# Token routing in one block ahead of the shared steps, scatter rows loaded by buffer, and the first expert pairs transposed ahead of the last shared down projection

## The chip, the cores and the metric

The kernel runs on one core of a Trainium2 chip. The metric is the device time of one execution in microseconds (us), as the median of several executions. The engines are named as in the profile: PE (TensorE, matrix products; PEld is its weight load), DVE (VectorE), ACT (ScalarE), POOL (GpSimd, here the sender of indirect DMAs) and SP (SyncE, here the queue of all other DMAs). Each engine runs its own instructions in order and waits on semaphores that others raise.

## The reference, cut to what matters

One transformer layer on x of 8 batches x 512 tokens x 256: layer norm, causal attention with 16 heads, residual; then layer norm, a mixture of experts and a shared gated feed-forward, residual. The second half is the part that matters here:

```python
shared = silu(x @ shared_w_gate.T) * (x @ shared_w_up.T) @ shared_w_down.T     # 704 wide
shared = shared * sigmoid(x @ shared_gate_w.T)
probs = softmax(x @ gate_w.T)                     # 16 experts
rw, sel = top_k(probs, 2); rw = rw / rw.sum(-1)   # two experts for each token
g, h = split(einsum('nd,edf->nef', x, w_gate_up)) # 128 wide each
expert_out = einsum('nef,efd,ne->nd', silu(g) * h, w_down, combine)
x = x + expert_out + shared
```

All products are made in three matmuls each, from a high and a low part of both factors (`exact_product`, lines 191 to 193), so every factor is split first: ACT writes the high part, DVE the rest (`..._hi`, `..._lo`).

## The kernel before

The program is two blocks, attention (lines 196 to 808, not touched) and the feed-forward part, `build_ffn`. The latter has three stages.

First half: batches 0 to 3 of the shared feed-forward, one after the other (`first_half`, `shared`). A batch is an **up pass** on PE (six blocks, the loop over j; 66 matmuls of 512 columns), with ACT's silu, DVE's product h and the split of h for each block; then PE transposes the next batch's x; then a **down pass** (72 matmuls of 256 columns); then DVE adds the result onto x1 (line 1305) and SP stores it. Beside the shared steps run:

- **Routing** in batch 0. Attention has left the gate logits and the top two experts of every token. DVE's `choices` marks them; PE's `ranks` counts, in two matmuls, how many earlier tokens took the same expert; the seven steps of `routing(j)` on DVE turn this into a slot for each token and choice, one step behind each block j of the up pass. `weights` and `experts_of_tiles` follow it.
- **The scatter** on POOL: with the slots, each row of normalised x (tile `srow`, two buffers, a batch each) is written to its two slots in `xg_dram` by indirect DMAs, 8 for a batch, 64 in all (line 1079). SP loads the rows of batch b when the scatters of batch b - 2 have landed (`rows_of`).
- **The experts' weights**: SP loads 16 experts into `stage` (two buffers), ACT and DVE split them into `ex`. An expert's load waits for DVE's split of the expert two before it (`w_split`); 5, 5 and 6 of them belong to batches 1, 2 and 3.

Tiles: 40 pairs of tiles of 128 slots, four pairs for each turn of a loop (`four_pairs`). SP loads a pair into `xg`, which is the memory of `srow`, PE transposes it (`transpose_x`), ACT and DVE split it (`split_x`, `lower_x`), PE multiplies by the experts, and the results go to `yg_dram`. The first two pairs are taken ahead of the loop, in `tiles()` of each engine.

Second half: batches 4 to 7 of the shared feed-forward, while POOL gathers the expert results (line 1091) and DVE adds them.

The order on each engine is the order in which the code is written. On SP, which does all plain loads and stores in one queue, it is for a batch:

```python
            load_x1(b)
            for e in range(EXPERTS_FROM[b], EXPERTS_FROM[b + 1]):
                if e >= 2:
                    sp.wait_ge(w_split, e - 1)
                sp.dma_start(stage[:, e % 2, :], experts[e]).then_inc(stage_in[e % 2], 16)
                if e % 2 and e // 2 < B - 2:
                    rows_of(e // 2 + 2)
            sp.wait_ge(y_done, TB * (b + 1))
```

Of the kernel before, what the change touches and what calls it, by code (L numbers as in the profile page):

```python
# [828 lines left out]
SLOTS = MOE_TILES * P  # L829
FIRST = 4  # L830
PARITY = B // 2
EXPERTS_FROM = [0, 0, 5, 10, 16]
TILES_BESIDE = {4: (0, 1, 1, 1, 1, 1, 2), 5: (1, 1, 1, 1, 1, 1, 1), 6: (1, 1, 1, 1, 1, 1, 1), 7: (1, 1, 1, 1, 1, 1, 1)}
assert sum(sum(v) for v in TILES_BESIDE.values()) == NT - TB
# [19 lines left out]
def build_ffn(nc, ctx, stacks, projected, w_lo, logits_all, top, index, slots, experts_of_four, weight, gate, x1_dram, xn2_dram, xg_dram, yg_dram, y1_dram,  # L854
# [110 lines left out]
    def _(sp):  # L965
# [3 lines left out]
        def load_x1(b):  # L969
            sp.wait_ge(x1_left, 16 * b)  # L970
            sp.dma_start(x1[:, :, :], item(x1_v, b)).then_inc(x1_in, 16)
# [11 lines left out]
        def first_half(b, more):  # L983
            load_next_xn(b, more)
            if b == 0:
                sp.wait_ge(slots_ready, 1)
            load_x1(b)
            for e in range(EXPERTS_FROM[b], EXPERTS_FROM[b + 1]):
                if e >= 2:
                    sp.wait_ge(w_split, e - 1)  # L990
                sp.dma_start(stage[:, e % 2, :], experts[e]).then_inc(stage_in[e % 2], 16)
                if e % 2 and e // 2 < B - 2:
                    rows_of(e // 2 + 2)
            sp.wait_ge(y_done, TB * (b + 1))
            sp.dma_start(item(y1_v, b), x1[:, :, :]).then_inc(x1_left, 16)

# [15 lines left out]
            store_pair(q + FOUR - 1, FOUR - 1)  # L1012

        def tiles():
            for par in range(2):
                sp.wait_ge(scattered[par], SCATTERS * PARITY)
            for n in range(FOUR):
                load_pair(n, n)
            sp.wait_ge(xT_ready, DK * FIRST)
            load_xn(FIRST)  # L1020
            fours_loop(sp, four_pairs)
            for n in range(FOUR):
                sp.wait_ge(moe_out[n], 4 * TILE_PAIRS)
# [71 lines left out]
    def _(act):  # L1095
# [5 lines left out]
        def shared(b, more, beside=None):  # L1101

            for j in range(FT + 1):
                n = b * FT + j
                if j < FT:
                    act.wait_ge(up_ready, n + 1)
                    act.wait_ge(h_done, n - 1 if j else n)
                    act.activation(silu[0:width(j), j % 2, :], ps[0:width(j), 2 + 2 * (j % 2), :], ACT.Silu).then_inc(silu_done, 1)  # L1108
                if j > 0:
                    act.wait_ge(h_done, n)  # L1110
                    if j == 1:
                        act.wait_ge(down_ready, b * 2)
                    act.activation(h_hi[0:width(j - 1), j - 1, :], h[0:width(j - 1), (j - 1) % 2, :], ACT.Copy).then_inc(h_hi_done, 1)
                if beside and j >= 1:
                    beside(j - 1)
            if more:
                split_xT(b + 1)

        def first_half(b, more):
            def split_expert(i):  # L1120
# [44 lines left out]

        def tiles():
            act.wait_ge(x1_left, 16 * FIRST)
            for par in range(2):
                split_x(par, par)
            fours_loop(act, four_pairs)  # L1170

        act.wait_ge(args_ready, 2)
# [4 lines left out]
    def _(dve):  # L1177
# [81 lines left out]
                dve.wait_ge(xT_hi_done, b * DK + (k + 1))  # L1259
                dve.tensor_tensor(out=xT_lo[:, k, :], in0=ps[:, k, :], in1=xT_hi[:, k, :].bitcast(f32), op=ALU.subtract).then_inc(xT_split, 1)  # L1260

        def routing(j):
            if j == 0:
                places_in_expert()
            elif j == 1:
                sums()
            elif j == 2:
                differences()
            elif j == 3:
                tiles_of_experts()  # L1270
            elif j == 4:
                slots_of_tokens()
            elif j == 5:
                chosen_slots()
            elif j == 6:
                slots_as_numbers()

        def shared(b, more, beside):

            for j in range(FT + 1):  # L1280
# [10 lines left out]
                                      in1=h_hi[0:width(j - 1), j - 1, :].bitcast(f32), op=ALU.subtract).then_inc(h_split, 1)  # L1291
                if j >= 1:
                    beside(j - 1)
                if b == 0:
                    routing(j)
            if b == 0:
                weights()
                experts_of_tiles()
            if more:
                split_xT(b + 1)  # L1300
            beside(FT)
            dve.wait_ge(x1_in, 16 * (b + 1))
            for t in range(TB):
# [60 lines left out]
                split_xT(FIRST)  # L1364

        def tiles():
            for par in range(2):
                lower_x(par, par)
            fours_loop(dve, four_pairs)

        def second_half(b, more):
# [20 lines left out]
        def start(b):  # L1392
            if b == 0:
                exponents()
            split_xT(b)
            if b == 0:
                choices()

        two_halves(start, first_half, tiles, second_half)

# [1 line left out]
    def _(pe):  # L1402
# [17 lines left out]
            pe.matmul(ps[:, COUNT_BANK, :], ones[:, :], flat, start=True, stop=True).then_inc(counts_ready, 1)  # L1420

        def shared(b, more):
            pe.wait_ge(xT_split, (b + 1) * DK)
            for j in range(FT):
                pe.wait_ge(h_done, b * FT + max(j - 1, 0))
# [4 lines left out]
                        last = exact_product(pe, ps[:, 2 + 2 * (j % 2) + i, :], (up_hi[:, at], up_lo[:, at]), (xT_hi[:, k, :], xT_lo[:, k, :]),  # L1430
                                             start=k == 0, stop=k == DK - 1)
                last.then_inc(up_ready, 1)
                if b == 0 and j == 0:
                    ranks()
            if b == 0:
                pe.wait_ge(counts_left, 1)
                pe.wait_ge(routing_steps, RANK_READ)
            if more:
                transpose_xn(b + 1)
            pe.wait_ge(y_done, b * TB)  # L1440
            if b == FIRST:
                pe.wait_ge(m_y, TILE_PAIRS)
# [73 lines left out]
            project_down(q + 3, 3, others[1])  # L1516

        def tiles():
            pe.wait_ge(xT_split, FIRST * DK)
            for par in range(2):  # L1520
                transpose_x(par, par)
            pe.wait_ge(h_done, FIRST * FT)
            pe.wait_ge(y_done, FIRST * TB)
            pe.wait_ge(w_split, E)
            pe.wait_ge(routed, 1)
            fours_loop(pe, four_pairs)
            pe.wait_ge(m_h, TILE_PAIRS)
            pe.wait_ge(m_hT_split, TILE_PAIRS)
# [60 lines left out]
```

## Time and profile before

| | us |
|---|---|
| median of 3 runs (lowest, highest) | 953.23 (950.98, 960.45) |
| the profiled execution | 953.44 |
| its span, first to last instruction | 951.7 |
| PE busy | 770.1 (81% of the span) |
| DVE, ACT, POOL busy | 525.0, 402.3, 356.3 |

PE's busy time counts matmuls from the first to the modelled end, so a busy PE may still run at the lower of its two clocks. A row of the timeline gives start, duration, engine, line, operation, output and inputs; in brackets stands the idle time of that engine just ahead and what ended it. "issue" is idle time in which the profile shows nothing that was waited for, "remote" a signal whose sender it doesn't name.

### The profile page before, as it was taken

To read this page: it belongs to the slowest core of one execution; us is meant where nothing else is said; L and a number is where in the kernel's file an instruction comes from. 1 tells how busy PE (TensorE), PEld (TensorE's weight loads), DVE (VectorE), ACT (ScalarE), POOL (GpSimd) and SP (SyncE) were. 2 spreads that over 40 slices of the span, in tenths; PEclk is the share of its full clock that TensorE was granted. 3 is DMA by queue.
4 is the path that set the end of the run, shared out by engine and by line. 5 is a ranking of instruction groups with operands and counts; after the bars stand their busy time and mean duration, and the time that the engine had idled before them with its cause. 6 is when DMAs were issued, how large, how long until landed. Compare 5 with 4: busy or idle time off the path is not lost. (4 is left out here: it accounts for less than half of the span.)

```text
span 951.7 us, 16359 instructions
## 1 busy us (share of the span) xinstructions
PE 770.1 (81%) x5617; PEld 583.3 (61%) x5619; DVE 525.0 (55%) x1158; ACT 402.3 (42%) x777; POOL 356.3 (37%) x658
## 2 busy tenths in 40 slices
PE   2588999999999999988759679488999993117997
PEld 2355665656566666655348568278999983116886
DVE  5467676768777676665047445153444443101677
ACT  3145565566556465555423134044565641000332
POOL 3215282736546282527320764630000037770000
PEclk9789999999999999988779879797999996556999
DMA  4776573838465665711140747465555554432333
GB/s 133 266 288 200 206 259 138 288 112 301 165 228 176 232 211 186 238 54 61 38 134 11 248 143 238 146 194 180 170 167 171 167 179 124 127 105 86 107 124 110
DMA packets 102500, 159.67 MB, mean 168 GB/s; under 512 B 7712, under 2 KB 78368, under 8 KB 98208
## 3 DMA queue, kind: packets, MB, share of 16 engines
q1 hardware_dynamic: 96288, 141.99, 44.5%
q0 software_dynamic: 6144, 16.79, 5.3%
q8 instruction: 41, 0.67, 0.3%
q14 instruction: 27, 0.22, 0.1%
HBM read 86.66 MB, written 71.83 MB: 167 GB/s over the span
## 5 line engine op out<-in xcount | busy, mean ns | idle before, releaser
L609 DVE TENSOR_REDUCE neg_max<-ps_w 128x1 f32<-128x512 f32 (+3 forms) x352 | 201.0, 632 | 66.5 <-PE ps_w L711 66.4
L546 ACT ACTIVATE probs<-ps_w 128x512 f32<-128x512 f32 x320 | 167.5, 610 | 30.6 <-PE ps_w L724 29.7
L408 POOL TENSOR_TENSOR pool_scratch<-minus_half 1x1 f32<-1x1 f32 x190 | 35.1, 185 | 260.1 <-ACT probs L546 221.2
L1091 POOL DMA_INDIRECT ex<-yg_dram,slots x64 | 61.5, 961 | 159.2 <-DMA yg_dram<-y 139.9
L1108 ACT ACTIVATE silu<-ps_f 128x512 f32<-128x512 f32 (+1 forms) x48 | 28.5, 597 | 197.9 <-PE ps_f L193 139.3
L191 PE MATMUL ps_f<-stacks 128*128 128x512 f32 x176 | 75.4, 429 | 24.4 <-DVE h L1287 12.5
L1079 POOL DMA_INDIRECT xg_dram<-srow,slots x64 | 67.2, 1050 | 72.4 <-DVE slots L1242 27.4
L438 POOL TENSOR_SCALAR_AFFINE_SELECT probs<-probs 128x256 f32<-128x256 f32 (+1 forms) x224 | 94.1, 431 | 0.0
L735 PE MATMUL ps_w<-probs,v_aug 128*32 128x512 f32 (+3 forms) x1024 | 81.0, 459 | 5.9 <-POOL probs L438 5.8
L192 PE MATMUL ps_f<-w_lo,h_hi 128*128 128x256 f32 (+1 forms) x192 | 56.3, 293 | 26.4 <-issue 26.4
L191 PE MATMUL ps_f<-stacks,h_hi 128*128 128x256 f32 (+1 forms) x192 | 57.7, 300 | 21.7 <-issue 21.7
L1287 DVE TENSOR_TENSOR h<-ps_f,silu 128x512 f32<-128x512 f32 (+1 forms) x48 | 33.1, 691 | 74.0 <-ACT silu L1108 50.9
L192 PE MATMUL ps_f<-xT_lo_f,stacks 128*128 128x512 f32 x176 | 73.6, 418 | 0.2 <-issue 0.2
L193 PE MATMUL ps_f<-stacks 128*128 128x512 f32 x176 | 72.8, 414 | 0.3 <-issue 0.3
L193 PE MATMUL ps_f<-stacks,h_lo 128*128 128x256 f32 (+1 forms) x192 | 56.6, 295 | 19.5 <-issue 19.4
L735 PEld LDWEIGHTS ps_w<-probs,v_aug 128*32 128x32 f32 x1024 | 32.6, 114 | 51.8 <-issue 35.7
L711 PE MATMUL ps_w<-mask,ident 128*128 128x128 bf16 (+2 forms) x352 | 59.6, 252 | 0.0
L191 PEld LDWEIGHTS ps_f<-stacks 128*128 128x128 f32 x176 | 35.6, 202 | 35.9 <-DVE h L1287 13.0
L554 ACT ACTIVATE o_raw<-ps_w 128x512 f32<-128x512 f32 x32 | 19.1, 598 | 86.0 <-PE ps_w L735 86.0
L706 PE MATMUL ps_w<-stacks 64*128 64x256 f32 (+3 forms) x256 | 40.3, 360 | 17.9 <-DMA stacks<-qk_dram 11.1
L192 PEld LDWEIGHTS ps_f<-w_lo,h_hi 128*128 128x128 f32 (+1 forms) x192 | 38.8, 202 | 24.7 <-issue 24.6
L193 PEld LDWEIGHTS ps_f<-stacks,h_lo 128*128 128x128 f32 (+1 forms) x192 | 38.9, 203 | 24.5 <-issue 24.5
(166 smaller groups left out, 1842.9 us busy)
## 6 DMA issues: line engine op xcount, KB each, us to landing
qk_dram<-projected SPq DMA_DIRECT2D x96, 256.0 KB, 3.9
stacks<-qk_dram SPq DMA_DIRECT2D x16, 1024.0 KB, 5.9
xg_dram<-zeros SPq DMA_DIRECT2D x20, 512.0 KB, 10.6
srow<-xg_dram SPq DMA_DIRECT2D x40, 256.0 KB, 2.8
q_st<-qk_dram SPq DMA_DIRECT2D x8, 1024.0 KB, 4.8
k_st<-qk_dram SPq DMA_DIRECT2D x8, 1024.0 KB, 8.3
projected<-experts SPq DMA_DIRECT2D x16, 384.0 KB
yg_dram<-projected SPq DMA_DIRECT2D x20, 256.0 KB, 2.2
```

Source lines behind the costliest of these rows:

```text
L191: pe.matmul(out, s_hi, m_hi, start=start, stop=False)
L192: pe.matmul(out, s_hi, m_lo, start=False, stop=False)
L193: return pe.matmul(out, s_lo, m_hi, start=False, stop=stop)
L408: ticks = Ticks(pool, pool_ticks, lambda: pool.tensor_tensor(out=pool_scratch[:, 0:1], in0=minus_half[0:1, 0:1], in1=minus_half[0:1, 0:1], ...
L438: masked = pool.affine_select(out=diagonal, in_=diagonal, compare_op=ALU.is_ge, fill=0.0, base=0, pattern=[[0, number], [1, P]], channel_m ...
L546: act.activation(probs[:, g, p * PAIR + half * BANK:p * PAIR + (half + 1) * BANK], ps_w[:, plan.bank(kind, which, half), :], ACT.Exp).then ...
L609: dve.tensor_reduce(out=neg_max[u][:, qt, first:first + len(heads)], in_=bank[:, 0:len(heads) * width].rearrange("p (h n) -> p h n", h=len ...
L706: pe.matmul(outs[half][:, i * width:(i + 1) * width], q_st[u][b % 2][rows, slot, qt * P:(qt + 1) * P], k_st[u][b % 2][rows, slot, 0:width] ...
L711: pe.matmul(blocks, ident16[:, :], mask16[:, :].unsqueeze(1).to_broadcast([P, len(heads), P]), start=False, stop=True)\
L735: made = pe.matmul(out[hh * STRIP:(hh + 1) * STRIP, kt * P:S], v_aug[b % 2][:, kt, group * GH + hh, :], probs[:, g, pair * PAIR + col:pair ...
L1079: pool.indirect_dma_start(out=xg_rows, out_offset=bass.IndirectOffsetOnAxis(ap=slots[:, c, n:n + 1], axis=0), in_=srow[:, b % 2, t, :], in ...
L1091: pool.indirect_dma_start(out=back[:, m, c, :], out_offset=None, in_=yg_rows, in_offset=bass.IndirectOffsetOnAxis(ap=slots[:, c, m:m + 1], ...
```

## The change

Four things move; no instruction of work is added or left out.

- DVE makes `choices` ahead of the split of batch 0's x, and then all seven routing steps in one go, ahead of the first h of batch 0; PE makes `ranks` ahead of batch 0's up pass. In every batch of the first half DVE splits the next batch's x ahead of `weights` and `experts_of_tiles` (which are only in batch 0).
- SP loads the rows of batch 2 already in batch 0, and those of batches 3 to 7 behind experts 1, 3, 4, 6 and 8 (before: 2 to 7 behind experts 1, 3, 5, 7, 9 and 11).
- SP waits for all scatters and loads the first four pairs behind the last expert of batch 3, ahead of that batch's store (before: behind the store).
- PE transposes the first two pairs between batch 3's up and down passes, and ACT and DVE split them there (before: in `tiles()`, behind that batch).

```diff
+ROWS_BEHIND = [1, 3, 4, 6, 8]
@@ SP, first_half
             load_x1(b)
+            if b == 0:
+                rows_of(2)
             for e in range(EXPERTS_FROM[b], EXPERTS_FROM[b + 1]):
                 if e >= 2:
                     sp.wait_ge(w_split, e - 1)
                 sp.dma_start(stage[:, e % 2, :], experts[e]).then_inc(stage_in[e % 2], 16)
-                if e % 2 and e // 2 < B - 2:
-                    rows_of(e // 2 + 2)
+                if e in ROWS_BEHIND:
+                    rows_of(3 + ROWS_BEHIND.index(e))
+            if not more:
+                for par in range(2):
+                    sp.wait_ge(scattered[par], SCATTERS * PARITY)
+                for n in range(FOUR):
+                    load_pair(n, n)
             sp.wait_ge(y_done, TB * (b + 1))
@@ SP, tiles: the same two loops taken out
@@ ACT, shared
             if more:
                 split_xT(b + 1)
+            elif beside:
+                for par in range(2):
+                    split_x(par, par)
@@ DVE, shared
                 if j >= 1:
                     beside(j - 1)
-                if b == 0:
-                    routing(j)
+            if more:
+                split_xT(b + 1)
+            elif b < FIRST:
+                for par in range(2):
+                    lower_x(par, par)
             if b == 0:
                 weights()
                 experts_of_tiles()
-            if more:
-                split_xT(b + 1)
@@ DVE, start
             if b == 0:
                 exponents()
+                choices()
             split_xT(b)
             if b == 0:
-                choices()
+                routing()
@@ PE, shared
+            if b == 0:
+                ranks()
             pe.wait_ge(xT_split, (b + 1) * DK)
...
-                if b == 0 and j == 0:
-                    ranks()
...
             if more:
                 transpose_xn(b + 1)
+            elif b < FIRST:
+                for par in range(2):
+                    transpose_x(par, par)
@@ ACT, DVE and PE, tiles: the calls for the first two pairs taken out
```

Three places show the order. On DVE, at the start of the feed-forward part, from the split of batch 0's x (`xT_lo`) on, this stood before; `y` and `projected` are the memories that routing uses, `h` and `h_lo` are batch 0's own:

```order
L1260 TENSOR_TENSOR xT_lo_f<-ps_f,stacks 128x512 [waits xT_hi_done] x2
L1190 CAST projected<-index 128x64
L1193 TENSOR_TENSOR y<-projected 128x512 [waits consts_done,routing_steps]
L1193 TENSOR_TENSOR y<-projected 128x512
L1196 TENSOR_TENSOR both<-y 128x512 [waits routing_steps]
L1287 TENSOR_TENSOR h<-ps_f,silu 128x512 [waits h_split,h_hi_done,silu_done]
L1208 COPY projected<-ps_f 128x512 [waits counts_ready]
L1209 COPY projected<-ps_f 128x512
L1287 TENSOR_TENSOR h<-ps_f,silu 128x512 [waits h_hi_done,silu_done,h_split,routing_steps,counts_left]
```

Now the choices stand ahead of that split, and behind it all of routing; this is its end and what follows (the line numbers are those of the changed kernel):

```order
L1235 TENSOR_TENSOR projected<-projected 128x512 [waits routing_steps]
L1236 TENSOR_TENSOR projected<-projected 128x512 [waits routing_steps]
L1240 TENSOR_TENSOR y<-y,projected 128x512 [waits routing_steps]
L1240 TENSOR_TENSOR y<-y,projected 128x512
L1245 TENSOR_REDUCE projected<-y 128x32 [waits routing_steps]
L1245 TENSOR_REDUCE projected<-y 128x32
L1247 CAST slots<-projected 128x64 [waits routing_steps]
L1285 TENSOR_TENSOR h<-ps_f,silu 128x512 [waits h_split,h_hi_done,silu_done] x2
```

The 18 instructions from the copy of the counts to the slots now stand in a row between the split and the first h.

On SP, from the last load of x1 in the first half (batch 3) to the loads of the pairs (`srow<-xg_dram`), before:

```order
L971 DMA projected<-x_dram 128x4x256 [waits x1_left]
L991 DMA projected<-experts 128x768 [waits w_split] x2
L981 DMA srow<-xn_dram 128x4x256 [waits scattered1]
L991 DMA projected<-experts 128x768 [waits w_split] x4
L995 DMA y_dram<-projected 128x4x256 [waits y_done]
L1000 DMA srow<-xg_dram 128x2x256 [waits scattered1,scattered0]
L1000 DMA srow<-xg_dram 128x2x256 x3
L967 DMA projected<-xn_dram 128x4x256 [waits xT_ready]
```

And now:

```order
L972 DMA projected<-x_dram 128x4x256 [waits x1_left]
L994 DMA projected<-experts 128x768 [waits w_split] x6
L1008 DMA srow<-xg_dram 128x2x256 [waits scattered1,scattered0]
L1008 DMA srow<-xg_dram 128x2x256 x3
L1003 DMA y_dram<-projected 128x4x256 [waits y_done]
L968 DMA projected<-xn_dram 128x4x256 [waits xT_ready]
```

The loads of the pairs have moved ahead of the batch's store and stand behind all six experts.

On PE, what the change puts between the last matmuls of batch 3's up pass and the first of its down pass:

```order
 L192 MATMUL ps_f<-xT_lo_f,stacks 128x512
 L193 MATMUL ps_f<-stacks 128x512
+L1469 MATMUL ps_f<-ident,srow 128x128 [waits moe_in0]
+L1469 MATMUL ps_f<-ident,srow 128x128 x3
+L1469 MATMUL ps_f<-ident,srow 128x128 [waits moe_in1]
+L1469 MATMUL ps_f<-ident,srow 128x128 x3
 L191 MATMUL ps_f<-stacks,h_hi 128x256 [waits h_split,y_done]
 L192 MATMUL ps_f<-w_lo,h_hi 128x256
```

The eight transposes wait for the first two pairs (`moe_in`), and the down pass is queued behind them.

## Rows read from the trace of the kernel before

**Rows 1.** Windows: length; busy (count) of PE, PEld, DVE, ACT, POOL; PEclk; DMA; GB/s.

```profile
497.80:516.10 18.30, 18.23 (x69) 14.38 (x71) 11.80 (x24) 5.57 (x11) 0.00 (x0) 0.86 0.16 51
516.70:525.60 8.90, 8.87 (x75) 8.54 (x72) 8.69 (x17) 2.10 (x4) 2.01 (x2) 1.00 0.14 42
530.00:553.00 23.00, 19.02 (x68) 14.88 (x69) 9.73 (x16) 7.66 (x13) 16.41 (x16) 0.85 0.80 269
553.60:571.00 17.40, 12.60 (x76) 10.64 (x73) 5.78 (x9) 3.45 (x6) 10.96 (x11) 0.80 0.29 106
571.00:588.10 17.10, 17.10 (x69) 13.71 (x69) 8.32 (x13) 7.38 (x12) 4.42 (x4) 0.90 0.77 245
588.70:597.60 8.90, 8.90 (x76) 8.64 (x74) 5.49 (x8) 4.18 (x7) 7.07 (x7) 1.00 0.58 183
...
618.50:630.10 11.60, 11.53 (x43) 9.25 (x44) 7.26 (x11) 6.38 (x11) 4.85 (x5) 0.84 0.72 238
630.10:638.90 8.80, 8.78 (x73) 8.45 (x71) 6.03 (x10) 3.86 (x6) 4.52 (x4) 1.00 0.53 161
788.50:871.00 82.50, 19.78 (x76) 16.66 (x74) 9.83 (x19) 4.05 (x7) 51.53 (x54) 0.53 0.34 101
642.00:653.00 11.00, 8.06 (x37) 7.70 (x38) 2.50 (x4) 2.18 (x4) 0.00 (x0) 0.53 0.65 207
```

**Rows 2.** Groups by line, POOL, 523 to 636: busy us, mean ns, idle before.

```profile
L1079 POOL DMA_INDIRECT xg_dram<-srow,slots x64 | 67.2, 1050 | 72.4 <-DVE slots L1242 27.4 <-DMA srow<-xn_dram 24.8 <-issue 20.2
```

**Rows 3.** Timeline of POOL: the last constant, then scatters and their pauses.

```profile
495.35 0.52 POOL L1072 MEMSET projected<- 128x512 f32 x1
523.29 1.27 POOL L1079 DMA_INDIRECT xg_dram<-srow,slots  x1 [27.42 <-DVE slots L1242]
...
582.53 0.96 POOL L1079 DMA_INDIRECT xg_dram<-srow,slots  x1 [14.92 <-DMA srow<-xn_dram]
...
613.18 0.96 POOL L1079 DMA_INDIRECT xg_dram<-srow,slots  x1 [0.30 <-issue]
624.03 0.96 POOL L1079 DMA_INDIRECT xg_dram<-srow,slots  x1 [9.89 <-DMA srow<-xn_dram]
```

**Rows 4.** Timeline of DVE: choices, first and last routing step, batch 2's first additions.

```profile
497.64 0.18 DVE L1190 CAST projected<-index 128x64 f32<-128x64 uint32 x1
...
504.36 0.68 DVE L1208 COPY projected<-ps_f 128x512 f32<-128x512 f32 x1
...
522.79 0.20 DVE L1242 CAST slots<-projected 128x64 int32<-128x64 f32 x1
...
607.28 0.88 DVE L1305 SCALAR_TENSOR_TENSOR projected<-ps_f,gate,projected 128x256 f32<-128x256 f32 x2 [11.09 <-remote]
```

**Rows 5.** Timeline of PE: starts behind a pause.

```profile
529.98 0.79 PE L191 MATMUL ps_f<-stacks 128*128 128x512 f32 x1 [4.41 <-DVE xT_lo_f L1260]
...
565.30 0.37 PE L192 MATMUL ps_f<-w_lo,h_hi 128*128 128x256 f32 x1 [0.85 <-issue]
...
618.57 0.80 PE L191 MATMUL ps_f<-stacks 128*128 128x512 f32 x1 [12.53 <-DVE h L1287]
...
644.16 1.94 PE L1468 MATMUL ps_f<-ident,srow 128*128 128x128 f32 x8 [5.28 <-DMA srow<-xg_dram]
646.88 0.57 PE L191 MATMUL ps_f<-ex,stacks 128*128 x1 [0.78 <-DVE xT_lo_f L1334]
```

**Rows 6.** Timeline of SP: issues of the last two experts and of the pairs.

```profile
628.97 3.12 SPq L991 DMA_DIRECT2D projected<-experts  x2
...
640.47 2.58 SPq L1000 DMA_DIRECT2D srow<-xg_dram  x4
```

**Rows 7.** The chain that ended last: start, us, what (stores, additions, pairs).

```profile
571.97 3.22 DMA y_dram<-projected
...
638.31 1.67 DVE projected L1305 x4
...
640.47 3.56 DMA srow<-xg_dram
```

More of the change, by code:

```diff
@@ L1014, in tiles @@
         def tiles():
[L1015 to L1018, printed above, removed]
             sp.wait_ge(xT_ready, DK * FIRST)
@@ L1167, in tiles @@
             act.wait_ge(x1_left, 16 * FIRST)
-            for par in range(2):
-                split_x(par, par)
             fours_loop(act, four_pairs)
@@ L1260, in split_xT, with routing @@
                 dve.tensor_tensor(out=xT_lo[:, k, :], in0=ps[:, k, :], in1=xT_hi[:, k, :].bitcast(f32), op=ALU.subtract).then_inc(xT_split, 1)
[L1262 to L1276, printed above, removed]
+        def routing():
+            places_in_expert()
+            sums()
+            differences()
+            tiles_of_experts()
+            slots_of_tokens()
+            chosen_slots()
+            slots_as_numbers()
         def shared(b, more, beside):
@@ L1366, in tiles @@
         def tiles():
-            for par in range(2):
-                lower_x(par, par)
             fours_loop(dve, four_pairs)
@@ L1518, in tiles @@
         def tiles():
-            pe.wait_ge(xT_split, FIRST * DK)
-            for par in range(2):
-                transpose_x(par, par)
             pe.wait_ge(h_done, FIRST * FT)
```

## The prediction

> **What bounds the kernel now.** I read the page first: TensorE (PE) is busy 81% of the span (the table above), so PE's idle stretches are what can be won. The change touches only the first half of the feed-forward part (four batches between 494 and 640 us) and the step from there to the expert tiles, so I then cut that stretch into PE's passes. Each batch has an up pass (66 matmuls) and a down pass (72). Undisturbed, they take 17.1 us (a start at half clock in it) and 8.9 us, in the windows from 571 and from 516.7 [rows 1]. The same windows show the disturbed ones: 23.0 for the up pass of batch 1, 17.4 for its down pass, and for the up pass of batch 3, from 597.6 to 618.5 and on to 630.1, 20.9 + 11.6 = 32.5. That is 5.9 + 8.5 + 15.4 = 30 us that PE lost, and all of it while POOL was sending its scatters, 64 indirect DMAs at some 1.27 us each, from 523.3 to some 635 [rows 2, 3]. Two things are to be seen there. First, within the down pass of batch 1 PE pauses with nothing to wait for, as for 0.85 us ahead of 565.30 [rows 5]. Second, signals of PE arrive late: the down pass of batch 2 ends at 597.6, yet VectorE (DVE) starts the additions that wait for it at 607.28 [rows 4], and PE then stands 12.53 us for an h that DVE could not make [rows 5]; the last scatter before that ended at 614.1 [rows 3]. What delays them the trace does not say. The rule that I take from it: a down pass beside running scatters makes PE slow or its signals late until POOL pauses, while an up pass alone goes on beside them (571 window; scatters from 582.5 on). The gathers later show the extreme: beside them the down pass of batch 4 takes 82.5 us [rows 1].
>
> **Part 1, routing in one go.** Routing is 18 DVE instructions, spread between the shared steps from 504.36 to 522.99 (the first and the last of the steps) [rows 4]; ten of them walk over 512 columns (0.6 to 1.2 us each, the first 0.68), eight are of 0.2 us like the last; by their own times they take 9.7, some 10.1 with the gaps. In one go they start when DVE is through with choices and the split of x. The choices, four instructions and 2.2 us from 497.64 on [rows 4], now stand ahead of that split, but their constants are not ready before POOL's 495.87 [rows 3], so the split (two of 0.65) ends at about 499.3 instead of 497.7, and routing at 509.4. The slots are ready some 13.5 us earlier. What is queued behind it on DVE is the first h. PE makes two blocks of the up pass without it. The third block needs it at 510.1; now it starts near 506 (the pass ends at 516.1 [rows 1], less half a block and three of 2.8). So it is four us later, and so is the end of the down pass, 529.7 for 525.6. In exchange the split of the next batch's x stands ahead of the weights and the table of experts (5.7 us of DVE from 522.99 on), and the 4.41 us that PE waited for it [rows 5] go. Batch 1 starts at 529.7 instead of 529.98. Sum of part 1: **0**; bounds -1 and +3 (if the clock stays down after PE's new pause).
>
> **Part 2, scatters earlier.** They begin at 509.7 instead of 523.29. Before, POOL paused 14.92 and 9.89 us for rows [rows 3]; the waits for rows sum to 24.8 [rows 2]. Now rows 2 are loaded when the scatters of batch 0 are through (about 522), so 24 scatters run without a pause to 509.7 + 24 x 1.27 = 540.2. Rows 3 stand on SP behind batch 0's result and two experts, which sets the next pause. The down pass of batch 0 (521 to 530), undisturbed so far, now lies beside scatters. Taking it as batch 2's went (issued at full pace, signals 10 to 15 us late or when POOL pauses): the signals come at about 543, and the up pass of batch 1, 24 matmuls into its work, ends 11.6 + 1 us later at 556, against 553. Rows 3 land at about 553; scatters 3 to 5 run to 584, over the down pass of batch 1; its signals come between 577 and 587, so that the up pass of batch 2 ends at 594 to 600 (before 588), its down pass beside scatters 6 and 7 (to 604 to 617). Batch 3 then runs the rest of its up pass undisturbed. It ends between 624 and 633, against 630.1; middle 628: **-2**. The bounds lie far apart, since the trace has this state with several prices. At best no pass loses anything, as the down pass of batch 3 (630.1 window, 8.8 us, scatters beside its first half only): 529.7 + 27 + 27 + 17 = 601 (-29). At worst every down pass stands still until POOL pauses, as beside the gathers, and the pause comes later with the results that rows hang on: 543 + 23 (its rest and an up pass), paused at 593, + 23, paused at 638, + 16 = 654 (+24).
>
> **Part 3, the first pairs ahead of the last down pass.** Let T be the end of batch 3's up pass (630.1). Before, from T: down pass 8.8, the additions, the store, loads of pairs issued at 640.47, 3.56 us to land [rows 7], transposes 1.94 at half clock, first expert matmul at 646.88 [rows 5], that is T + 16.8. Now PE has the transposes between up and down, and they wait for the loads. These stand on SP behind the last expert, which waits for DVE's split two experts before; that issue ended at 632.09 [rows 6], T + 2.0. So the first pair lands at T + 2.0 + 3.6 = T + 5.6, the second 0.65 later, transposes to T + 7.9. PE, which had h for the down pass at T, is idle for 5.6 us. After an idle of 5.28 us [rows 5] its clock was at the lower level (1.2 GHz; mean 0.53 of full over 642 to 653 [rows 1]): the down pass takes 8.8 and 1.7 to 3 more, to T + 19. DVE adds 1.67 [rows 7], so the experts begin near T + 20.5. ScalarE (ACT) has its first silu there behind the store (3.22 us, as in batch 1 [rows 7]), 0.8 us later than PE could give it. In exchange the first expert matmuls no longer run at half clock: two blocks at 2.9 instead of 1.7 us and four transposes, 2.8 us. Net 20.5 + 0.8 - 2.8 - 16.8 = **+2**. In batch 2, where no signal was late, the fourth split came 1.5 us later than in this batch: +4; without the drop of the clock 0. Bounds -1 and +5.
>
> The issue that ended at 632.09 [rows 6] is where a rule of the Trainium skill stands against my working. DMA: Bandwidth & Descriptors, section Rules for kernel authors, says to issue a DMA early, compute, and wait late, so that its fixed cost is hidden; by it part 3 would give some 6 us. The same page, section Anatomy of one DMA, says that a wait happens on the issuing sequencer ahead of the dispatch, and with that the trace agrees: the pairs can't leave before the expert that SP holds back.
>
> What else moves: the store of batch 3 and the load of batch 4's xn now follow four pair issues (2.58 us) that are long over by then: nothing. DVE's two splits of x stand ahead of batch 3's additions and are done before them. The gathers wait for the last expert results and shift with them; nothing after 648 changes in kind.
>
> **Sum.** 953.44 (span 951.7 and 1.74 around it) + 0 - 2 + 2 = 953.4. The median of the three runs, 953.23, is the same. Forecast **953**, no change that can be told: less than 1% is about what a measurement here can't tell from none.
>
> **Rivals.** (a) *The loads are covered, and the scatters leave the last batches alone.* If SP reaches the pairs 4 us before T, PE goes straight on, and T + 16.8 shrinks to T + 1 + 8.8 + 1.7 = T + 11.5, less 2.8: -8; with an up pass of batch 3 as batch 2's, 10 us more. It would give 935 to 945. For it speaks that scatters end 20 to 30 us earlier, against it that the last expert, not the scatters, holds the pairs. (b) *POOL's unbroken run holds PE.* The point is the down pass of batch 0: if it stands still from 523 until POOL pauses at 540, and batches 1 and 2 likewise, part 2 is +24 and the time about 978; half of it, 965. For it speak the gathers, against it that beside scatters the same pass took 17.4 and 8.9 us. (c) *The scatters don't end earlier*, since rows 3 to 7 hang on batch results that are late: they end near 630 as before, PE waits for pairs some 3 us longer than in part 3, 956.
>
> **Chances.** Forecast with (c) 0.53, (a) 0.22, (b) and its half 0.25. Faster by over 1% 0.21, within 1% 0.53, slower 0.26. The range takes most of (a) and (b)'s half: 938 to 969.
>
> **What would show it.** Right: the last routing step near 509.5, the first scatter right behind it, a POOL pause near 540; batch 0's down pass or its additions late; PE idle some 5 us ahead of the first transposes of pairs, with the last expert's issue just ahead of the loads. Wrong: down passes of 9 us beside scatters with additions right behind them (then a), or one of over 25 us (then b); pairs landed before T.

## The result and the profile after

The changed kernel is slower: **971.07 us** (median of 10 runs, 963.05 to 979.58) beside 956.84 for the kernel before on the same chips (10 runs, 950.98 to 963.24), a ratio of 1.0133 with a 95% interval of 1.0097 to 1.017. The profiled execution took 972.02 with a span of 970.3, which is 18.6 more than before. The forecast was 953, its range 938 to 969.

The same windows as [rows 1], for the kernel after: the passes in order, up and down for batches 0 to 2, the up pass of batch 3, its down pass behind the pairs, and the down pass of batch 4 beside the gathers.

```profile
500.40:522.50 22.10, 19.10 (x68) 15.03 (x69) 13.87 (x25) 4.47 (x8) 9.35 (x9) 0.84 0.25 87
523.10:550.20 27.10, 14.54 (x76) 12.37 (x73) 10.25 (x23) 2.93 (x6) 14.73 (x15) 0.69 0.27 94
550.20:566.60 16.40, 15.74 (x68) 12.43 (x69) 8.51 (x14) 7.18 (x12) 2.20 (x3) 1.00 0.72 229
567.30:585.80 18.50, 12.88 (x75) 10.61 (x73) 5.33 (x8) 3.89 (x7) 14.01 (x14) 0.73 0.51 175
585.80:615.80 30.00, 21.42 (x69) 15.42 (x69) 8.81 (x15) 7.16 (x12) 10.06 (x10) 0.71 0.49 160
616.50:625.10 8.60, 8.60 (x75) 8.35 (x73) 5.51 (x8) 3.86 (x7) 6.46 (x8) 1.00 0.53 189
625.10:648.70 23.60, 17.30 (x66) 13.32 (x66) 9.52 (x16) 7.58 (x13) 6.71 (x7) 0.86 0.46 156
655.90:665.30 9.40, 9.40 (x74) 9.10 (x72) 1.86 (x4) 0.60 (x1) 0.00 (x0) 0.91 0.01 2
808.10:889.70 81.60, 20.82 (x75) 15.87 (x73) 9.84 (x19) 4.05 (x7) 51.85 (x54) 0.54 0.35 102
```

The second row is the new loss: batch 0's down pass, 8.9 us in [rows 1], takes 27.1. The DMA engines are busy 0.27 of that window, and 0.72 of the undisturbed up pass behind it, so their load alone does not explain it. Over undisturbed passes (17.1 and 8.9) the four batches lose 18.2 there, 9.6 in batch 1's down pass, 12.9 in batch 2's up pass and 6.5 in batch 3's, 47 us where it was 30.

POOL's group of scatters and its timeline, the first scatter of each unbroken run, answer to [rows 2, 3]:

```profile
L1083 POOL DMA_INDIRECT xg_dram<-srow,slots x64 | 65.4, 1021 | 71.3 <-DMA srow<-xn_dram 39.1 <-issue 18.6 <-DVE slots L1247 13.5
```

```profile
510.55 1.27 POOL L1083 DMA_INDIRECT xg_dram<-srow,slots  x1 [13.53 <-DVE slots L1247]
...
563.79 0.96 POOL L1083 DMA_INDIRECT xg_dram<-srow,slots  x1 [21.69 <-DMA srow<-xn_dram]
...
611.86 1.75 POOL L1083 DMA_INDIRECT xg_dram<-srow,slots  x1 [17.42 <-DMA srow<-xn_dram]
```

The scatters begin 12.7 us earlier and yet end at 633.6, near the 635 of before, because waits for rows grew from 24.8 to 39.1 us. The runs are 24, 24 and 16 scatters long (to 542.1, 594.4 and 633.6). In the kernel before they are 16, 16, 24 and 8, for beside the two pauses of [rows 3] there is a short one, which my prediction left out:

```profile
546.22 0.96 POOL L1079 DMA_INDIRECT xg_dram<-srow,slots  x1 [1.91 <-issue]
```

It stands at the first scatter of batch 2, where the program waits for that batch's rows; the profile names no cause here, but puts the like pause of 1.77 us in the kernel with part 3 alone (below) down to the load of the rows. Short as it is, it lets a signal through: ACT's step that had stood 3.57 us for PE starts at 545.58, 1.3 us into it. The change loads these rows in batch 0, and the pause is gone.

DVE's last step of routing and its first additions of batches 0, 1 and 2 [rows 4], then PE's starts behind a pause [rows 5]:

```profile
510.04 0.20 DVE L1247 CAST slots<-projected 128x64 int32<-128x64 f32 x1
...
549.62 1.66 DVE L1304 SCALAR_TENSOR_TENSOR projected<-ps_f,gate,projected 128x256 f32<-128x256 f32 x4 [12.62 <-PE ps_f L193]
...
598.10 1.66 DVE L1304 SCALAR_TENSOR_TENSOR projected<-ps_f,gate,projected 128x256 f32<-128x256 f32 x4 [24.14 <-remote]
...
628.66 0.89 DVE L1304 SCALAR_TENSOR_TENSOR projected<-ps_f,gate,projected 128x256 f32<-128x256 f32 x2 [5.34 <-remote]
```

```profile
510.90 0.80 PE L191 MATMUL ps_f<-stacks 128*128 128x512 f32 x1 [3.00 <-DVE h L1285]
...
527.77 0.28 PE L192 MATMUL ps_f<-w_lo,h_hi 128*128 128x256 f32 x1 [1.01 <-issue]
...
537.06 0.37 PE L191 MATMUL ps_f<-stacks,h_hi 128*128 128x256 f32 x1 [1.74 <-issue]
...
544.85 0.37 PE L192 MATMUL ps_f<-w_lo,h_hi 128*128 128x256 f32 x1 [1.02 <-issue]
...
637.14 0.79 PE L191 MATMUL ps_f<-stacks 128*128 128x512 f32 x1 [6.30 <-DVE h L1285]
...
654.05 2.17 PE L1469 MATMUL ps_f<-ident,srow 128*128 128x128 f32 x8 [5.32 <-DMA srow<-xg_dram]
...
667.53 0.38 PE L191 MATMUL ps_f<-ex,stacks 128*128 x1 [2.21 <-issue]
...
791.86 0.47 PE L191 MATMUL ps_f<-stacks 128*128 128x512 f32 x1 [0.97 <-DVE xT_lo_f L1265]
```

From 527 to 545 PE does one matmul at a time and then stands for 0.3 to 1.7 us with nothing to wait for; 2.8 us behind the last scatter of the run it goes on without standing, up to 548.4 still at the lower of its two clocks (granted 0.50). Batch 1's down pass ends at 585.8, yet its additions start at 598.10, 3.7 us behind the end of the second run. So both effects of before are there again, slow matmuls and late signals, and both end with a pause of POOL.

SP's last expert and the pairs [rows 6]:

```profile
643.30 7.28 SPq L994 DMA_DIRECT2D projected<-experts  x4
650.68 1.92 SPq L1008 DMA_DIRECT2D srow<-xg_dram  x4
```

Batch 4 starts at 772.32 in the kernel before:

```profile
772.32 0.47 PE L191 MATMUL ps_f<-stacks 128*128 128x512 f32 x1 [0.97 <-DVE xT_lo_f L1260]
```

**Where the 18.6 us lie.** Attention's end (the transposes of batch 0's x are through at 497.47 and 496.36): 1.1. From there to the end T of batch 3's up pass, 151.2 for 133.7: **17.5**. From T to the start of batch 4, 143.2 for 142.2: 1.0. From there to the end, 178.4 for 179.4: -1.0. So the loss is in the first half, ahead of T, where part 2 lies.

### The profile page after: what moved, and what is told of

It reads as the page before. It is cut to its first block and busy times, and to the rows that moved or that the text cites. A ratio compares the mean times of both kernels' runs of the same rounds, so it can differ in the third digit from the quotient of the medians.

```text
span 970.3 us, 16354 instructions
## 1 busy us (share of the span) xinstructions
PE 776.3 (80%) x5617; PEld 584.6 (60%) x5619; DVE 525.0 (54%) x1158; ACT 402.1 (41%) x777; POOL 355.5 (37%) x658
## 5 line engine op out<-in xcount | busy, mean ns | idle before, releaser
L1083 POOL DMA_INDIRECT xg_dram<-srow,slots x64 | 65.4, 1021 | 71.3 <-DMA srow<-xn_dram 39.1
L192 PE MATMUL ps_f<-w_lo,h_hi 128*128 128x256 f32 (+1 forms) x192 | 58.7, 306 | 29.5 <-issue 29.4
L1304 DVE SCALAR_TENSOR_TENSOR projected<-ps_f,gate,projected 128x256 f32<-128x256 f32 x32 | 13.5, 478 | 105.8 <-PE ps_f L193 73.7
L191 PEld LDWEIGHTS ps_f<-stacks,h_hi 128*128 128x128 f32 (+1 forms) x192 | 40.1, 209 | 25.1 <-issue 24.3
## 6 DMA issues: line engine op xcount, KB each, us to landing
xg_dram<-zeros SPq DMA_DIRECT2D x20, 512.0 KB, 10.6
```

Of the source, the lines that this page charges most:

```text
L191: pe.matmul(out, s_hi, m_hi, start=start, stop=False)
L192: pe.matmul(out, s_hi, m_lo, start=False, stop=False)
L1083: pool.indirect_dma_start(out=xg_rows, out_offset=bass.IndirectOffsetOnAxis(ap=slots[:, c, n:n + 1], axis=0), in_=srow[:, b % 2, t, :], in ...
```

## The experiments

**One part at a time.** Each is the kernel before with one part of the change.

```diff
 (part 1)  choices() ahead of split_xT(0); ranks() ahead of the up pass;
           all steps of routing behind split_xT(0)
 (part 2) +            if b == 0:
          +                rows_of(2)
          -                if e % 2 and e // 2 < B - 2:
          -                    rows_of(e // 2 + 2)
          +                if e in ROWS_BEHIND:
          +                    rows_of(3 + ROWS_BEHIND.index(e))
 (part 3)  pairs loaded behind the last expert, transposed ahead of the down pass
```

> Only part 1 of the change (routing in one block), with the old schedule of rows. Theory S (an unbroken run of scatters holds PE's down pass until POOL pauses): POOL has rows of two batches only, its first run is 16 scatters from 510.5 to about 531 in place of 24 to 542, so batch 0's down pass ends near 539 and not at 550; time 955 to 967. Rival R (the order on DVE and PE in batch 0 is what costs, not the scatters): the pass ends near 550 as in the changed kernel, time near 971.

Measured 958.64, ratio 1.0031 (0.9986 to 1.0076): no difference. Its scatters begin 13.1 us behind attention's end, as in the changed kernel (26.9 before), so an earlier start alone showed no cost. The first run of POOL is 16 long and ends at 534.0, and the down pass beside it ends at 543.0 after 17.4 us.

> The kernel before with only the new schedule of rows (part 2 without part 1). Slots come at 523 as before, rows 2 near 534 and the others sooner, so that pauses for rows get fewer. Theory S (the length of the unbroken run counts): PE loses more than the 30 us of before, the last up pass ends 5 to 20 us later, time 960 to 975. Rival (scatters cost only through their place in batch 0): no change, 950 to 960.

Measured 972.40, ratio 1.0259 (1.0175 to 1.0344). The schedule of rows alone costs more than the whole change (1.0133). Its POOL sends 48 scatters without a pause (524.0 to 586.3); batch 1's up and down passes beside them:

```profile
530.70:568.00 37.30, 20.55 (x68) 15.81 (x69) 8.82 (x14) 6.14 (x10) 28.51 (x29) 0.73 0.67 227
568.90:600.10 31.20, 13.75 (x75) 11.86 (x73) 6.79 (x11) 5.17 (x9) 13.46 (x14) 0.67 0.24 88
```

They take 68.5 us in place of 26.

> Only part 3 (first pairs ahead of the last down pass). By my prediction's sum +2 (-1 to +5), 952 to 959 beside a before of 954 to 957. Rival: the pairs are what lengthened the changed kernel (first expert matmul there 18.8 us after the end of the last up pass, 16.8 before), 965 or more.

Measured 965.83, ratio 1.0151 (1.0069 to 1.0234): the rival's number, but not by its reason. From T to the first expert matmul it is 18.9 us (16.8 before), as in the changed kernel; T itself lies 10.7 us later behind attention's end. POOL's runs are 16, 16 and 32 there, and 16, 16, 24 and 8 before: the rows of the last batch were asked for 5 us sooner behind attention's end, and a pause fell out. A second profile:

> The kernel before with part 3 alone, once more, for a second profile. If the joined second run of 32 scatters was chance, a pause for the last rows is back and the last up pass ends 130 to 137 us behind attention's end, time 950 to 958. If part 3 brings it about, the runs are 32 and 32 again, 960 to 970.

It took 956.01, with runs of 16, 16, 24 and 8 but a last pause of only 2.1 us, T 4.8 later than before, 20.0 from T to the first expert matmul. And a second profile of the kernel before:

> The kernel before once more, unchanged, for a second profile. If the runs of scatters are set by the code, they are 32, 24 and 8 again, with the last up pass ending 134 us behind attention's end. If the loads of rows and the scatters race each other, the last run joins another one in some executions, and the pass ends up to 10 us later.

944.62, runs of 16, 16, 24 and 8, the last pause 4.80 us (9.89 in [rows 3]), T 130.2 us behind attention's end. So that pause moves from one execution to the next. Whether part 3 has a hand in making it shorter stays open.

**Holding POOL back in batch 0**, in the changed kernel:

```diff
+            if n == TB:
+                pool.wait_ge(y_done, TB)
```

> The changed kernel with one more wait: POOL sends the rows of batch 0 (8 scatters, to about 521) and then stands until batch 0's additions are done. Theory S: batch 0's down pass takes 9 to 10 us in place of 27.1 and ends near 533; the later batches lose some 30 us as before the change; time 950 to 962. Rival R (order of batch 0): the pass still takes over 20 us. Rival P (what counts is the number of scatters beside PE, wherever they lie): the loss of 18 us comes back in batches 1 to 3, time 968 to 974.

Measured 970.81, ratio 1.0185 (1.0119 to 1.0251). Batch 0's down pass is free, as theory S said, and the time is rival P's. The two passes, batch 0's and batch 1's down pass:

```profile
521.90:530.80 8.90, 8.90 (x76) 8.64 (x74) 8.43 (x17) 2.65 (x6) 0.00 (x0) 1.00 0.18 59
553.00:596.40 43.40, 17.96 (x76) 14.45 (x74) 7.34 (x12) 4.47 (x8) 25.00 (x26) 0.59 0.33 112
```

With rows always at hand POOL's second run became 40 long, and the next down pass took 43.4 us. Theory S as I had put it, a matter of batch 0, fell; what holds across the runs is their length. PE's loss beside and just behind a run, over 17.1 and 8.9:

| run of scatters without a pause | PE loses | kernel |
|---|---|---|
| 8 | 0 | this one, first run |
| 16 | 6.5 | the changed kernel, third run |
| 16 | 8.5 | routing alone, first |
| 16 and 16, 1.9 us between | 14.4 | before, first two |
| 24 | 15.4 | before, third |
| 24 | 18.2; 22.5 | the changed kernel, first and second |
| 40 | 39 | this one, second run |
| 48 | 42.5 | rows alone, first run |

**Holding POOL in every batch** (waits at 8, 26 and 44 scatters, rows 5 to 7 later):

> The changed kernel with POOL held in every batch: 8 scatters in batch 0, then 18, 18 and 20 behind the additions of batches 0, 1 and 2 (rows 5 to 7 loaded somewhat later, so that SP doesn't wait for a held scatter). Theory S: down passes of batches 0 to 2 take 9 to 12 us, the last up pass ends at 605 to 625 instead of 648.7, time 935 to 950. Rival P: the lost time stays, 965 or more.

Measured 949.46, ratio 0.9964 (0.9924 to 1.0005), at the upper end of theory S's range. T comes at 622.4, but the down passes of batches 1 and 2 still take 16.7 and 14.1 us beside runs of 18, and the pairs, which wait for the last run, start 14.6 us behind T.

**Without scatters**, in both kernels; the waits for them become waits for the loads of rows:

```diff
-                pool.indirect_dma_start(out=xg_rows, ...).then_inc(scattered[b % 2], 16)
```

> The changed kernel with the 64 scatters left out (the experts then work on the zeros that the rows are filled with; every other instruction stays). Theory S: without scatters no pass is held, batches take 27 us, the last up pass ends near 603 instead of 648.7, time 920 to 930, and within 5 us of the kernel before with the same left out. Rival R (the order on DVE, PE and SP costs by itself): 15 us or more above that one.

> The kernel before with the 64 scatters left out in the same way. Both theories: the 30 us that passes lost go, the last up pass ends near 601, time 918 to 930. What tells them apart is the distance to the changed kernel without scatters: Theory S under 5 us, rival R 15 or more.

Measured 923.47 and 916.31 (ratios to the kernel before 0.967, 0.9601 to 0.9738, and 0.9595, 0.9532 to 0.9659). The distance of 7 is between the two theories, and the traces place it: behind attention's end T comes 2.4 us *earlier* in the changed kernel (103.6 for 106.0), batch 4 starts 2.8 later behind T (144.0 for 141.2), and the rest of the span of the two profiles, 177.2 for 172.1, differs only in how batches 4 and 5 fare beside the gathers. So without scatters the change gives -2.4 ahead of T and +2.8 behind it, and the scatters' new places are worth 17.5 + 2.4, some **20 us** ahead of T.

**Plain copies in place of scatters** (the same blocks to fixed places):

```diff
-                pool.indirect_dma_start(out=xg_rows, out_offset=..., in_=srow[:, b % 2, t, :], ...)
+                pool.dma_start(xg_dram[2 * n + c], srow[:, b % 2, t, :])
```

> The changed kernel; POOL sends the same 64 blocks of rows (128 rows of 1 KB each) as plain DMAs to fixed places instead of scatters by slots (the experts then work on wrong rows). If what holds PE is the row-wise addressing of the indirect DMAs, passes are undisturbed, 918 to 930, as without scatters. If any unbroken run of POOL's DMAs does it, batch 0's down pass takes over 20 us again, 965 to 975.

Measured 927.54, ratio 0.9709 (0.9618 to 0.98): as without scatters. The down passes of batches 0 to 2 take 8.6, 8.9 and 8.6 us.

```profile
L1083 POOL DMA_DIRECT2D xg_dram<-srow x64 | 34.5, 547 | 55.5 <-DMA srow<-xn_dram 42.0 <-DVE slots L1246 13.5
```

A plain copy busies POOL for 0.55 us, a scatter of the same bytes for 1.02, and beside these copies PE isn't held, so the bytes alone are not the cause. But POOL was through with each buffer sooner and then stood for rows. Its timeline starts so, and goes on with runs of 8 and pauses of 2.5 to 10.6 us:

```profile
510.14 8.84 POOL L1083 DMA_DIRECT2D xg_dram<-srow  x16 [13.53 <-DVE slots L1246]
521.45 4.27 POOL L1083 DMA_DIRECT2D xg_dram<-srow  x8 [2.48 <-DMA srow<-xn_dram]
545.63 4.27 POOL L1083 DMA_DIRECT2D xg_dram<-srow  x8 [19.91 <-DMA srow<-xn_dram]
```

So no unbroken run of 24 stood beside a down pass, and whether such a run of plain copies would hold PE, as the expectation's second case has it, is not shown.

**Pauses.** In the changed kernel and in the kernel before, POOL waits behind every 8 scatters until they have landed:

```diff
+            if t == TB - 1:
+                pool.wait_ge(scattered[b % 2], SCATTERS * (b // 2 + 1))
```

> The changed kernel; POOL waits behind every 8 scatters until they have landed, some 3 us, so that no run is longer than 8. Theory S with a backlog that a pause of 2 to 3 us clears (runs of 8 cost PE nothing so far): passes take 17 and 9 to 11 us though the same scatters lie beside them, last up pass ends at 605 to 620, time 930 to 950. Rival P (each scatter beside PE costs its share, pauses don't clear): PE loses 40 us or more as in the changed kernel, time 965 to 980.

> The kernel before with the pause behind every 8 scatters and nothing of the change. Theory S: what the change cost was the longer unbroken runs alone, so with pauses in both the two kernels stand within 1% of each other: 930 to 942, the changed kernel with pauses at 937. Rival (the change costs beside that): 925 or less.

Measured 937.32 (0.9819, 0.9732 to 0.9906) and 938.61 (0.9806, 0.9749 to 0.9862). The same 64 scatters lie beside the same passes, with seven pauses of 1.7 to 5.5 us, and the changed kernel takes 34 us less (971.07 and 937.32, on two chips; by the two ratios some 30). Its first three down passes, beside scatters:

```profile
521.90:530.70 8.80, 8.80 (x75) 8.54 (x73) 8.36 (x16) 2.83 (x6) 6.60 (x6) 1.00 0.39 134
553.80:562.60 8.80, 8.80 (x75) 8.54 (x73) 5.47 (x9) 3.15 (x6) 5.87 (x6) 1.00 0.34 129
584.50:599.80 15.30, 9.97 (x75) 9.55 (x73) 6.17 (x10) 3.14 (x6) 10.69 (x10) 0.84 0.42 147
```

In none of them does PE stand in "issue" for 0.5 us or more. The third, and the up passes of batches 1 and 2 (22.4 and 21.2 us), wait 3.9 to 5.3 us for DVE's h: ACT has the next expert's split ahead of its own step for h, and that expert arrives late (ACT waits 9.05 us for it in the third pass). So T comes 121.3 us behind attention's end, 151.2 without pauses and 103.6 without scatters. With pauses the two kernels stand together in time, so what the change cost was the longer runs. They don't stand together at T: it comes 114.2 behind attention's end in the kernel before, which then waits 13.58 us for its last scatters.

> The changed kernel with a pause behind every 4 scatters instead of 8; the scatters then end some 25 us later. Backlog theory: passes come nearer to 17 and 9 us than with 8, but the pairs wait for the last scatter: the last up pass ends at 608 to 618, time 930 to 945. If pauses help only by putting scatters elsewhere, the passes lose as much as with 8, time 940 to 960.

Measured 948.62, ratio 0.9918 (0.9889 to 0.9947), T at 625.6: worse than with 8. Down passes wait for the cause seen just above. SP and ACT in batch 2:

```profile
583.27 0.38 SPq L982 DMA_DIRECT2D srow<-xn_dram  x1
583.69 0.98 SPq L994 DMA_DIRECT2D projected<-experts  x2
597.77 0.38 SPq L982 DMA_DIRECT2D srow<-xn_dram  x1
598.19 0.51 SPq L994 DMA_DIRECT2D projected<-experts  x1
```

```profile
602.79 0.84 ACT L1133 ACTIVATE ex<-projected 128x768 fp32r<-128x768 f32 x1 [10.89 <-DMA projected<-experts]
603.54 0.61 ACT L1119 ACTIVATE h_hi<-h 64x512 fp32r<-64x512 f32 x1
```

SP holds the fifth expert of the batch behind rows that wait for slower scatters; ACT waits for that expert with h's high part queued behind it, and PE stands 10.03 us for h. So more pauses cost time by way of the rows.

**Part 3 beside pauses**, on the kernel before:

> The kernel before with pauses behind every 8 scatters and part 3 alone, to be set against 938.6 without part 3. If part 3 costs what its own place shows (first expert matmul 2 to 4 us later behind the last up pass), 938 to 943. If it costs 12 us by itself, as it measured without pauses, 948 or more.

Measured 948.53, ratio 0.9993 (0.9941 to 1.0045), where pauses alone gave 0.9806: the rival's number again, and here the place shows why. PE's first transpose of pairs, with part 3 and, in the kernel with pauses alone, without it:

```profile
631.49 0.90 PE L1476 MATMUL ps_f<-ident,srow 128*128 128x128 f32 x3 [23.75 <-DMA srow<-xg_dram]
```

```profile
631.76 0.45 PE L1470 MATMUL ps_f<-ident,srow 128*128 128x128 f32 x1 [13.58 <-DMA srow<-xg_dram]
```

The scatters end at 627 in both, 18 to 19 us behind T. Without part 3 the down pass lies in that wait; with it the down pass stands behind the transposes, and the first expert matmul comes at 645.15 instead of 634.48. So part 3 costs 2 us where scatters end before T and some 10 where they end late.

**The gathers.** In the changed kernel POOL sends 16 for each batch and stands until that batch's additions are done; then both kernels with that, with a pause behind 8 gathers, and with the pauses in the scatters:

```diff
+            if m and m % 8 == 0:
+                pool.wait_ge(y_done, TB * (FIRST + m // 8))
+            if m % 8 == 4:            # the two kernels with both paced
+                for n in range(TB):
+                    pool.wait_ge(gathered[n], 32 * (m // TB))
```

> The changed kernel; of the 64 gathers behind the experts POOL sends 16 for each batch and then stands until that batch's additions are done. Theory S: the down pass of batch 4, 82.5 us beside gathers in an unbroken run, takes 9 to 25 us, time 915 to 940. Rival (gathers hold PE whatever their spacing): the 74 us come back over batches 4 to 7, 965 or more.

> The kernel before with pauses behind every 8 scatters, and 16 gathers for each batch of the second half with a pause behind the first 8 of them. If the two losses are separate, the gains add up: 954 less 17 and less some 45, 885 to 905. If a pass is held by any indirect DMA beside it, 930 or more.

> The changed kernel with the same two edits. Theory S: within 1% of the kernel before with them (parts 1 and 3 together -3 to +4). Rival: 10 us or more above it.

Measured 935.65 (0.9823, 0.9755 to 0.9891), then **884.52** (0.9248, 0.9195 to 0.9301) and **880.58** (0.9197, 0.9143 to 0.925). The down pass of batch 4, 82.5 us in [rows 1], the up pass behind it and the up pass of batch 6, in the kernel before with both paced:

```profile
773.80:782.70 8.90, 8.86 (x74) 8.64 (x73) 6.23 (x12) 2.21 (x5) 6.77 (x8) 1.00 0.64 187
783.40:799.60 16.20, 15.61 (x68) 12.35 (x68) 10.21 (x20) 4.27 (x8) 8.50 (x9) 1.00 0.65 216
811.30:835.70 24.40, 19.92 (x68) 15.60 (x69) 10.26 (x21) 5.07 (x9) 15.86 (x16) 0.79 0.61 194
```

Gathers are beside all three; only the last, with 16 in a row, still loses time. Both versions beat both kernels by more than 70 us, and the change is worth 4 us in them, no difference that can be told.

> The changed kernel with both paced, and the first four pairs loaded ahead of the last expert and not behind it. If SP's wait for that expert is what keeps the pairs 5.5 us behind the end of the up pass, PE's idle time there falls to 0 to 3 us, and the time to 874 to 879 from 880.6. If the scatters hold the pairs as well, nothing changes, and the last expert comes later: 880 to 884.

Measured 881.40, ratio 0.9318 (0.9239 to 0.9398). Without this edit it was 880.58 and 0.9197, on another chip, where the kernel before took 957.01 (here 949.31). By either measure there is no gain, and it is not the 874 to 879 of the first case. PE's wait ahead of the pairs fell from 5.87 to 2.82 us, as that case had it, and the total doesn't show it.

## Why the prediction was wrong, point by point

**What bounds the kernel**: right in kind. Scatters make PE slow and its signals late until POOL pauses; without scatters both kernels fall to 916 to 924.

**Part 1** (0, bounds -1 and +3): right. The slots were ready at 510.2 (509.4 forecast), the third block waited for h to 510.90 (510.1), the wait for the split of x went, and the part alone measured no difference. (Eleven of the 18 steps walk over 512 columns, not ten; the sum of their times holds.) Without scatters batch 1 starts 0.5 us later behind attention's end than in the kernel before (34.4 for 33.9). The 2.4 us by which T comes earlier there arise behind that, mostly in batch 2's up pass, and were not in my sum.

**Part 2** (-2, bounds -29 and +24): this is the step that failed. It measured about +20, near the worst of my bounds: T at 648.7 where I had 628. The events were the ones foretold, the first scatter at 510.55, a pause at 542.1 (540.2), rows 3 at 563.8 (553). What failed is the choice that stood behind it: "Taking it as batch 2's went (issued at full pace, signals 10 to 15 us late or when POOL pauses)". Batch 0's down pass was not issued at full pace; it took 27.1 us and ended 8 us behind the run, at 550.2, and everything from there shifted: batch 1's up pass ended at 566.6 (556), batch 2's at 615.8 (594 to 600). About half of the miss had arisen by 566.6; the rest came beside the second run of 24, from there to 615.8, 49.2 us where I had 38 to 44. The row that I chose, batch 2's 8.9 us, was not the nearest one. That pass began 6 us into a run of scatters and was through 15 us into it; batch 0's now begins 13 us into one. PE's first stand with nothing to wait for (0.2 us or more) came 12.9 and 18.7 us into the second and third run of the kernel before, and 16.2 and 9.0 us into the first two of the changed one, so batch 2's pass was through about when the stands begin. Batch 4's at 788.5, which began 13 us into the gathers, was the likeness, and I had it down as the extreme. The first gather:

```profile
775.48 0.99 POOL L1091 DMA_INDIRECT ex<-yg_dram,slots  x1 [139.94 <-DMA yg_dram<-y]
```

In the changed kernel itself batch 2's down pass starts 4.6 us into the third run and takes 8.6.

My rule that a down pass beside scatters is what hurts was too narrow also: rows alone shows an up pass of 37.3 us. How long POOL has been sending without a pause counts, for either pass. And I counted a 1.91 us pause of the kernel before as none, which the change took away. Part 2 holds an earlier start and earlier rows: the start alone, which comes with part 1 in its experiment, showed no cost (1.0031), and the rows alone measured 1.0259. So the cost came with rows at hand sooner, by which runs join.

**Part 3** (+2, bounds -1 and +5): right for this kernel. PE stood 5.32 us for the pairs (5.6 forecast), behind SP's issue of the last expert, and batch 4 started 1.0 later behind T. Two of its terms were off and partly cancelled: the first expert matmul came at T + 18.8 and not T + 20.5 (16.8 before), since the down pass took 9.4 us where I had 10.5 to 11.8, and by batch 4 only 1.0 of the 2.0 us was won back, where I had 2.8 less 0.8. It priced only the case in which the scatters are through first; the experiment beside pauses gave some 10 where they aren't.

**The rivals.** (b) held the cause and the point from which it decides: batch 0's down pass stood until POOL paused. Its two prices, 965 and 978, lie on either side of the time. It had 0.25, and the range ended at its half. (a) fell with the last expert ahead of the pairs. (c) was true as well, since scatters ended near 634, but the pairs waited for the expert and not for them, so its 956 was a matter of 3 us in another place.

On the Trainium skill's rule to issue a DMA early and wait late (DMA: Bandwidth & Descriptors, section Rules for kernel authors): in two places the trace here doesn't bear it out. The pairs, asked for ahead of the down pass, came 5.3 us behind T, and PE stood for them, where before it did the down pass in that time. The loads of rows, issued earlier, took POOL's pauses away, and alone cost 2.6%. Scatters issued earlier with the old loads made no difference that can be told.

**What is shown and what is open.** Shown: indirect DMAs in a long row hold PE and its signals, pauses of 1.7 to 5.5 us free it, and the same bytes as plain copies, in runs of at most 16 and then 8, don't do it. Open: whether a long row of plain copies would, and what makes slow matmuls and late signals. The Trainium skill (NOTIFIC — the notification-queue block, section Overflow: three behaviours, one of which stalls the engine) says that the block which writes an engine's trace records can hold an engine back when its inner queues are full; no run here shows whether that is at work.

## What to carry to other kernels

Read how long a series of indirect DMAs has already run when a pass begins beside it, not only whether it is there. In these runs a series of 8 cost the pass beside it nothing, and a wait of POOL for its own DMAs behind every 8 was cheap (1.7 to 5.5 us each); behind every 4 it gave less back. Taking away a pause, by rows that are at hand sooner, can cost more than an earlier start gives. Work moved ahead of a wait must not be what used to fill it.

## What the runs showed of the hardware that was not expected

- With 8 gathers between pauses a down pass beside them took 8.9 us; in an unbroken run of 64 it took 82.5. Pacing both series took 72 us off a kernel of 957.
- A scatter of 128 rows of 1 KB busied POOL for 1.02 us and held PE in long runs; a plain copy of the same block took 0.55 us and did not, in runs of 8 and 16.
- The pause ahead of the last scatters was 9.89 and 4.80 us in two executions of the kernel before.
